# Spreading the head strips of q and k on TensorE instead of through DRAM, in a three-block transformer kernel

## The chip, the cores and the metric

The kernel runs on one core of one Trainium2 chip. The metric is the device time of one execution in microseconds, as the median of the runs shown. Everything is float32; some products take operands rounded to the format fp32r.

## The reference

`x` is 8 x 256 tokens of 128 features (2048 tokens). The layer is

```python
x = x + 0.5 * ffn(layernorm(x))          # round 0
x = x + attn(layernorm(x))               # retention, 8 heads
x = x + 0.5 * ffn(layernorm(x))          # round 1

# ffn(x): softmax attention with H = 16 heads of DK = 8, then a routed MLP
h = LN(x); q, k, v = split(h @ w_qkv + b_qkv)
o = softmax(q k^T / sqrt(8)) v           # per sequence of 256, per head
x = x + o @ w_o + b_o
h = LN(x); logits = h @ gate_w + gate_b  # top 2 of 8 experts, softmax weights
return x + sum over the two experts of weight * (relu(h W1 + b1) W2 + b2)
```

The change is in the softmax attention of `ffn`, which runs twice.

## The kernel before, in words

**Stages.** Each engine runs the same list (`run`): the attention of round 0, its experts, retention, the attention of round 1, its experts. Attention works on chunks of 512 tokens (two sequences); four chunks are a round. I call them the first to eighth chunk (n = 0 to 7). A chunk has eight steps s = 0 to 7: a step is one sequence and four of the sixteen heads. `head` runs ahead of the first chunk of a round, `tail` behind the last one. The order of the work on each engine is written out by hand; engines meet by semaphores, and each engine's queue is in order.

**Strips.** A head has only 8 features. The scores (L1268, `scores`) are products over 32 rows: strip j of 32 partitions holds the 8 rows of a head's q in high part, high part again, low part, and 8 rows for the maximum; k has high, low, high, and a row of ones. So high and low parts of the fp32r split are multiplied in one product. To get from the projection to strips, rows must move between partitions and be repeated. Before, ScalarE writes `hi` (L1042), VectorE `low` (L687), SyncE stores both in DRAM (L421, L422), waits, and loads twelve pieces of 32 rows for q into `qs` and twelve for k into `ks` (L427); the ones and zeros come by DMA once a round (L414). GpSimd rounds the strips to fp32r, `qp` (L523) and `kp` (L525), in sixteen casts of 128x256 a chunk, in `round_rows`: each waits until the old chunk's step with the same s has used its part.

**A step.** TensorE turns the negated row maxima (L1250); VectorE adds them to q (`qm`, L758); TensorE makes the first pair of heads' scores of the next step (L1268), the transposed scores with the maximum subtracted (L1284), this step's extra, the value products of the step before (L1304), the second pair's scores and transposed scores, the transpose of the step before's output (L1312), and the first value products. VectorE takes maxima from PSUM (L705, `biggest`), twice a step; ScalarE the exponentials (L1092), twice a step, and copies the output (`ou`, L1055); VectorE divides (`weigh`, L696 and L698, writing `o_tm`), and the next L1250 waits for this.

**Extras.** One projection or transposition per step shares PSUM bank 5: for the next chunk HT (transpose of z, L1222) in step 0, Q and K (L1237) in steps 3 and 4, V (L1242) in step 7; for the chunk before OT in 1, X1P (L1324, `attended`) in 2, H2T in 5, LOGITS (L1338) in 6. VectorE's norms stand behind `weigh` at the end of steps: stats2 in 2, rows2 (L727) and the residual's `xn` (L681) in 3, the statistics of chunk n+2 (L654) in 5, its rows z (L670) in 7. GpSimd's part of a norm is a chain of seven small instructions (`pre`, L484 to L502).

**Head.** GpSimd's `head` casts all sixteen pieces, then runs `pre` for the next chunk. VectorE's `head` makes the low parts, the statistics and z of the next chunk, and only then the first two maxima. SyncE's queue holds, in this order, the weight loads (`ident`, `vec`, `wqk`, `wv`, `wo`, `bo_bc`), the rest of x, the strips of chunk 0, and the bulk loads (experts, retention).

**Retention** (L1529 to L1576) has its own written order; in its last chunk, at step u = 3, GpSimd runs `PoolFfn.pre(NCH)` for round 1.

Of the kernel before, what the change touches and what calls it, by code (L numbers as in the profile page):

```python
# [16 lines left out]
P = 128  # L17
SEQ = 256
# [16 lines left out]
GNW, GNB, G1, L1B, G2, L2B, BV, BQK = 0, 8, 16, 17, 18, 19, 20, 21  # L35
# [12 lines left out]
def constants(NT):  # L48
# [9 lines left out]
    for h in range(HR):  # L58
# [6 lines left out]
    aug = np.zeros((2, DK, GA * CH), np.float32)  # L65
    aug[1, 0] = 1.0
# [5 lines left out]
        "c_decay": dec.astype(np.float32).reshape(P, HR * 3 * P), "c_aug": aug,  # L72
# [4 lines left out]
def laid_out(w):  # L77
# [5 lines left out]
    def tiles(v):  # L83

        return v.reshape(-1, P, v.shape[1]).transpose(2, 0, 1)

    qkv, bias = w["L0_ffn_w_qkv"], w["L0_ffn_b_qkv"]
# [8 lines left out]
        "vec": np.concatenate(gn + ln + [bias[2 * D:, None]] + [by_strip(bias[None, k * D:(k + 1) * D]).T for k in range(2)], 1),  # L96
# [6 lines left out]
def build(nc, a, out):  # L103
# [6 lines left out]
    with ctx:  # L110
# [3 lines left out]
        def sg(name, per):  # L114
# [10 lines left out]
        vec = sb("vec", [P, 23])  # L125
# [24 lines left out]
        rows = sb("rows", [P, NT, D])  # L150
        ws = sb("ws", [P, 3, WROW])
# [39 lines left out]
        xn = sb("xn", [P, CT, D])  # L191
        hT = sb("hT", [P, CH])
        hi = sb("hi", [P, 2, CH], F32R)
        low = sb("low", [P, 2, CH])
        qs = sb("qs", [P, GA, CH])
        ks = sb("ks", [P, GA, CH])
        qp = sb("qp", [P, GA, CH], F32R)
        kp = sb("kp", [P, GA, CH], F32R)
# [33 lines left out]
        qk_d = [nc.dram_tensor("qk%d" % k, [2, P, CH], F32, kind="Internal").ap() for k in range(2)]  # L232
# [8 lines left out]
        aug = sg("aug", 128)  # L241
        f = {k: sg("f_" + k, v) for k, v in dict(
            stat=8, rstd=1, xn=4, z=4, xnb=1, hTp=1, hT=1, qkp=2, hi=2, low=2, bounce_q=32, bounce_k=32, strip_q=192, strip_k=192, rounded=16, vps=1, vaug=1,
# [75 lines left out]
        HT, Q, K, V = 0, 3, 4, 7  # L319
        OT, X1P, H2T, LOGITS = 1, 2, 5, 6  # L320
        FIRST_BANK = {HT: 0, Q: 6, K: 7, V: 1}

        def extra_bank(e_n, slot, first):
            return FIRST_BANK[slot] if first else 5

# [83 lines left out]
        class SpFfn:  # L409
            @staticmethod  # L410
            def fixed_rows(e):
                for k, strips in enumerate((qs, ks)):
                    for j in range(4):
                        e.dma_start(strips[32 * j + AUG:32 * j + 32, :, :], a["c_aug"][k].rearrange("d (g t) -> d g t", g=GA)).then_inc(aug.sem, 16)  # L414

            @staticmethod
            def strips(e, n):

                for k, (dst, bounced, strip) in enumerate(((qs, f["bounce_q"], f["strip_q"]), (ks, f["bounce_k"], f["strip_k"]))):
                    e.wait_ge(f["low"].sem, f["low"](n, k + 1))  # L420
                    e.dma_start(qk_d[k][0], hi[:, k, :].bitcast(F32)).then_inc(bounced.sem, 16)  # L421
                    e.dma_start(qk_d[k][1], low[:, k, :]).then_inc(bounced.sem, 16)  # L422
                    wait_earlier(e, f["rounded"], n, 0)
                    e.wait_ge(bounced.sem, bounced(n, 32))
                    for j in range(4):
                        for i, part in enumerate(((0, 0, 1), (0, 1, 0))[k]):
                            e.dma_start(dst[32 * j + 8 * i:32 * j + 8 * i + 8, :, :],  # L427
                                        qk_d[k][part, 32 * j:32 * j + 32, :].rearrange("(d g) t -> d g t", g=GA)).then_inc(strip.sem, 16)

# [5 lines left out]
        def _(e):  # L435
# [6 lines left out]
            SpFfn.fixed_rows(e)  # L442
            SpFfn.strips(e, 0)
# [15 lines left out]
            for n in range(1, NCH):  # L459
                SpFfn.strips(e, n)  # L460
# [4 lines left out]
            SpFfn.fixed_rows(e)  # L465
            SpFfn.strips(e, NCH)
            load_experts(e)
            for n in range(NCH + 1, 2 * NCH):
                SpFfn.strips(e, n)
# [1138 lines left out]
```

## Time and profile before

| | us |
|---|---|
| runs, median of 3 | 1116.16 (1112.97 to 1120.67) |
| the profiled execution | 1110.4 |
| its span, first to last instruction | 1108.2 |
| TensorE busy | 847.5 (76%) |
| VectorE busy | 615.8 (56%) |
| ScalarE busy | 465.9 (42%) |
| GpSimd busy | 384.3 (35%) |
| mean granted TensorE clock | 0.839 of 2.4 GHz |
| chain that ended last | TensorE 51%, VectorE 21%, issue 11%, GpSimd 8%, DMA 5% |

Times in the trace count from the first instruction. A row of the timeline gives the start, the time from the first start to the last end of a merged group, the engine (PE is TensorE, PEld its weight loads, DVE VectorE, ACT ScalarE, POOL GpSimd, SPq SyncE's queue), the line, what is written from what, and, in brackets, how long the engine stood idle ahead of it and what ended that. PEclk is the clock that TensorE was granted; 1.0 is 2.4 GHz and 0.5 is 1.2 GHz.

### The profile page before, as it was taken

The numbers are of one execution on the slowest core, as the hardware profiler recorded it, in microseconds if no ns is written. First come the engines' busy times: TensorE is split into PE (matmuls) and PEld (weight loads), VectorE is DVE, ScalarE is ACT, GpSimd is POOL, SyncE is SP. The second block draws the span as 40 slices with busy tenths as digits, with TensorE's granted clock in tenths as the row PEclk, the third lists the DMA queues.
The fourth block names the chain that finished last, engine by engine and source line by source line (L and its number), as shares of the span: only waits on it lengthen the run. The fifth ranks groups of instructions, "written<-read, shape, count | busy, mean of one in ns | idle before, by whom it ended". The sixth has DMA issues, their size and how long they took to land.

```text
span 1108.2 us, 17642 instructions
## 1 busy us (share of the span) xinstructions
PE 847.5 (76%) x5718; PEld 621.5 (56%) x5718; DVE 615.8 (56%) x1594; ACT 465.9 (42%) x1026; POOL 384.3 (35%) x578
## 2 busy tenths in 40 slices
PE   2087888998799958999999887049686869869990
PEld 1044444554699836777878765024343435469990
DVE  1065757556355646787888653036374645635562
ACT  1043444434377623554555533014243533437760
POOL 2303030206064173566666642020303020606415
PEclk8567989779699977898999977558698987879995
DMA  5783030301133221110111100542122130113322
GB/s 125 216 273 77 24 73 25 71 1 39 33 100 96 71 76 39 39 38 1 39 39 39 39 1 13 112 161 59 37 51 46 34 62 1 39 32 99 96 70 77
DMA packets 58265, 71.12 MB, mean 64 GB/s; under 512 B 9152, under 2 KB 45760, under 8 KB 56256
## 3 DMA queue, kind: packets, MB, share of 16 engines
q1 hardware_dynamic: 54080, 61.60, 22.1%
q0 software_dynamic: 4096, 8.40, 2.6%
q8 instruction: 47, 0.77, 0.3%
q14 instruction: 42, 0.34, 0.1%
HBM read 38.90 MB, written 22.68 MB: 56 GB/s over the span
## 4 chain that ended last, share of the span: by engine, by line
PE 51%; DVE 21%; issue 11%; POOL 8%; DMA 5%; ACT 2%; SPq 2%; DVEq 0%; POOLq 0%; ACTq 0%
PE ps L1462 8%; PE ps L1472 7%; PE ps L1304 7%; DVE msp L705 5%; PE ps L1284 3%; PE ps L1268 3%; PE ps L1529 3%; POOL rows L579 3%; PE ps L1555 2%; DMA qk<-low 2%; PE ps L1543 2%; DVE swap L958 2%; DMA ks<-qk 2%; PE ps L1222 2%; SPq L427 2%
## 5 line engine op out<-in xcount | busy, mean ns | idle before, releaser
L1092 ACT ACTIVATE pt<-ps 128x1024 f32<-128x1024 f32 x128 | 131.0, 1023 | 301.8 <-PE ps L1284 301.8
L705 DVE TENSOR_REDUCE msp<-ps 128x4 f32<-128x1024 f32 x128 | 156.4, 1223 | 125.2 <-PE ps L1268 124.9
L1304 PE MATMUL ps<-pt,vaug 128*32 128x256 f32 x1024 | 161.4, 444 | 0.0
L1268 PE MATMUL ps<-kp,qp 32*128 32x256 f32 x512 | 72.5, 372 | 92.6 <-POOL kp L525 60.8
L1152 ACT ACTIVATE hid<-ps,ws 128x128 f32<-128x128 f32 x368 | 104.9, 368 | 46.8 <-PE ps L1462 46.8
L1268 PEld LDWEIGHTS ps<-kp,qp 32*128 32x128 f32 x512 | 44.0, 216 | 137.5 <-issue 99.7
L1462 PE MATMUL ps<-hTe,ws 128*128 128x128 f32 x736 | 102.1, 283 | 5.2 <-DVE ws L892 3.3
L1472 PE MATMUL ps<-ws,hid 128*128 128x128 f32 x736 | 97.6, 275 | 0.7 <-ACT hid L1152 0.7
L1462 PEld LDWEIGHTS ps<-hTe,ws 128*128 128x128 f32 x736 | 91.7, 196 | 7.8 <-issue 4.7
L892 DVE COPY ws<-wpack 128x1156 f32 x92 | 71.8, 781 | 40.3 <-DVE osb L901 38.4
L563 POOL DMA_INDIRECT xs<-rows,sidx x64 | 68.3, 1067 | 68.6 <-DVE sidx L877 49.9
L1304 PEld LDWEIGHTS ps<-pt,vaug 128*32 128x32 f32 x1024 | 56.2, 121 | 62.6 <-issue 42.1
L1472 PEld LDWEIGHTS ps<-ws,hid 128*128 128x128 f32 x736 | 89.6, 192 | 1.1 <-ACT hid L1152 1.1
L579 POOL DMA_INDIRECT rows<-os,sidx x64 | 65.0, 1016 | 67.8 <-DMA os<-osb 35.2
L1194 ACT ACTIVATE oh<-ps,ors 128x128 f32<-128x128 f32 x128 | 51.5, 454 | 81.4 <-DVE ors L999 81.4
L1284 PE MATMUL ps<-qm,kp 32*128 32x256 f32 x512 | 64.8, 331 | 27.0 <-DVE qm L758 26.9
L1284 PEld LDWEIGHTS ps<-qm,kp 32*128 32x128 f32 x512 | 46.8, 214 | 38.5 <-issue 36.8
L1555 PE MATMUL ps<-qr,kr 64*128 64x256 f32 x128 | 47.7, 455 | 11.3 <-DVE kr L964 11.3
L1250 PE MATMUL ps<-ident,msp 128*128 128x128 f32 x128 | 30.3, 324 | 32.4 <-DVE msp L705 23.2
L525 POOL CAST kp<-ks 128x256 fp32r<-128x256 f32 x64 | 25.7, 401 | 80.4 <-DMA ks<-qk 80.4
L670 DVE TENSOR_SCALAR z<-x_sb,mv,r 128x128 f32<-128x128 f32 x32 | 8.9, 340 | 79.1 <-POOL r L502 79.1
L523 POOL CAST qp<-qs 128x256 fp32r<-128x256 f32 x64 | 25.6, 401 | 77.1 <-DMA qs<-qk 67.8
(151 smaller groups left out, 1650.1 us busy)
## 6 DMA issues: line engine op xcount, KB each, us to landing
wpack<-in_wmoe SPq DMA_DIRECT2D x2, 4112.0 KB, 19.5
qs<-qk SPq DMA_DIRECT2D x96, 64.0 KB
ks<-qk SPq DMA_DIRECT2D x96, 64.0 KB
xt<-xs SPq DMA_DIRECT2D x92, 64.0 KB, 1.9
os<-osb SPq DMA_DIRECT2D x92, 64.0 KB, 1.5
qk<-hi SPq DMA_DIRECT2D x16, 256.0 KB, 2.7
qk<-low SPq DMA_DIRECT2D x16, 256.0 KB, 6.0
swap<-qr SPq DMA_DIRECT2D x32, 128.0 KB
```

What stands on the lines that cost most here:

```text
L563: e.indirect_dma_start(xs_d[g], bass.IndirectOffsetOnAxis(ap=sidx[:, g, k, i:i + 1], axis=0), rows[:, GT * g + i, :], None).then_inc(m["sc ...
L579: e.indirect_dma_start(rows[:, GT * k + i, :], None, os_d[g], bass.IndirectOffsetOnAxis(ap=sidx[:, g, k, i:i + 1], axis=0)).then_inc(gathe ...
L705: e.tensor_reduce(msp[:, s % 2, :, 64 * pr + AUG:64 * pr + AUG + 33:32].rearrange("p q j -> p j q"), ps[:, score_banks(2 * s + pr), :].rea ...
L892: e.tensor_copy(ws[:, k % 3, :].unsqueeze(1), wpack[:, bass.ds(x, 1), :]).then_inc(m["ws"].sem, 1)
L1092: e.activation(pt[:, u % 2, :, :], ps[:, 2:4, :], ACT.Exp, scale=float(DK) ** -0.5).then_inc(f["pexp"].sem, 1)
L1152: e.activation(hid[:, t % 2, i, :], ps[:, t % 2, i * P:(i + 1) * P], ACT.Relu, bias=ws[:, k % 3, WB1 + i:WB1 + i + 1]).then_inc(m["hid"].s ...
L1268: last = e.matmul(bank[:, jj, q * SEQ:(q + 1) * SEQ], qp[j:j + 32, g, lo + q * P:lo + (q + 1) * P], kp[j:j + 32, g, lo:lo + SEQ], start=Tr ...
L1284: last = e.matmul(ps[:, 2 + jj, q * SEQ:(q + 1) * SEQ], kp[j:j + 32, g, lo + q * P:lo + (q + 1) * P], qm[j:j + 32, s % 2, :], start=True, ...
L1304: last = e.matmul(ps[32 * j:32 * j + 32, 4, 0:SEQ], vaug[:, n % 2, at:at + 32], pt[:, u % 2, jj, k * SEQ:(k + 1) * SEQ], start=(k == 0), s ...
L1462: last = e.matmul(ps[:, t % 2, i * P:(i + 1) * P], ws[:, k % 3, i * P:(i + 1) * P], hTe[:, t % 2, :], start=True, stop=True)
L1472: last = e.matmul(ps[:, 2 + t % 2, 0:D], hid[:, t % 2, i, :], ws[:, k % 3, WW2 + i * D:WW2 + (i + 1) * D], start=(i == 0), stop=(i == FT - 1))
L1555: e.matmul(ps[:, u % 2, 0:SEQ], qkr[1][j:j + DR, bb, hp, 0:P], qkr[0][j:j + DR, bb, hp, :], start=True, stop=True)
```

## The change

`qs`, `ks`, the DRAM buffers and SyncE's part (`SpFfn`) are removed. A tensor `sel` of zero-one matrices, in the memory of the experts' `ws`, is built by GpSimd from the identity: one memset of 2048 columns and six copies of 128 columns, ahead of everything in round 0 (behind the wait for the six weight loads) and behind `pre(NCH)` in retention for round 1. For each of q and k and each of the four groups, two products of 128x512 (`sel` with hi, `sel` with low) add up a whole strip tile in PSUM. ScalarE (in the head, VectorE for k) takes it out with a bias that holds the row of ones, rounding it to fp32r. In steps 3 to 6 two such tiles a step go through banks 0 and 1, behind the second transposed scores; the next step's scores wait for ScalarE's evacuation. In the head eight tiles go through banks 2, 3 and 5. `qp`, `kp` and `xn` have two buffers by chunk. The extras Q and X1P change places (2 and 3); `xn` is made in step 0, the statistics of n+2 in step 1, z of n+2 in step 2, stats2 in 3, rows2 in 4, halved in 5. GpSimd's `head` is only `pre`.

```diff
-        HT, Q, K, V = 0, 3, 4, 7
-        OT, X1P, H2T, LOGITS = 1, 2, 5, 6
+        HT, Q, K, V = 0, 2, 4, 7
+        OT, X1P, H2T, LOGITS = 1, 3, 5, 6
+        SPREAD = {3: ((0, 0), (0, 1)), 4: ((0, 2), (0, 3)), 5: ((1, 0), (1, 1)), 6: ((1, 2), (1, 3))}
+        FIRST_SPREAD = tuple((k, g) for g in range(GA) for k in range(2))
...
-            SpFfn.fixed_rows(e)
-            SpFfn.strips(e, 0)
...
         class PoolFfn:
+            def selections(e, rnd):
+                e.memset(sel[:].bitcast(F32), 0.0).then_inc(picks.sem, 1)
+                e.wait_ge(picks.sem, picks(rnd, 1))
+                columns = ident[:].rearrange("p (j d g) -> p g j d", d=DK, g=GA)
+                for k, part, i in ((0, 0, 0), (0, 0, 1), (0, 1, 2), (1, 0, 0), (1, 0, 2), (1, 1, 1)):
+                    e.tensor_copy(sel[:, k, part, :, :].rearrange("p g (j i d) -> p g j i d", i=4, d=DK)[:, :, :, i, :], columns).then_inc(picks.sem, 1)
...
             def head(e, n):
-                for s in range(8):
-                    PoolFfn.round_rows(e, n, s)
                 PoolFfn.pre(e, n + 1)
...
             def steps(e, n):
...
-                if not closes(n):
-                    for s in range(8):
-                        PoolFfn.round_rows(e, n + 1, s)
...
                     if u == 3 and not after:
                         PoolFfn.pre(e, NCH)
+                        PoolFfn.selections(e, 1)
...
+            e.wait_ge(ld["w"], 16 * NLD_W)
+            PoolFfn.selections(e, 0)
             run(e, PoolFfn, PoolMoe, PoolRet)
...
(VectorE, head, behind low_part)
+                for i, (k, g) in enumerate(FIRST_SPREAD):
+                    if k:
+                        e.wait_ge(f["spread"].sem, f["spread"](n, i + 1))
+                        e.tensor_scalar(kp[:, n % 2, g, :], ps[:, first_spread_bank(i), :], vec[:, BAUG + 1:BAUG + 2], None, ALU.add).then_inc(f["strip_k"].sem, 1)
...
(ScalarE)
+            def strip(e, n, i, k, g, bank):
+                e.wait_ge(f["spread"].sem, f["spread"](n, i + 1))
+                dst, done = ((qp, f["strip_q"]), (kp, f["strip_k"]))[k]
+                e.activation(dst[:, n % 2, g, :], ps[:, bank, :], ACT.Identity, bias=vec[:, BAUG + k:BAUG + k + 1]).then_inc(done.sem, 1)
...
                     grown(2 * s + 1)
+                    if new is not None:
+                        for i, (k, g) in enumerate(SPREAD.get(s, ())):
+                            ActFfn.strip(e, new, GA * k + g, k, g, i)
...
(TensorE)
+            def spread(e, n, k, g, bank):
+                for part, src in enumerate((hi, low)):
+                    last = e.matmul(ps[:, bank, :], sel[:, k, part, g, :], src[:, k, :], start=(part == 0), stop=(part == 1))
+                last.then_inc(f["spread"].sem, 1)
...
                     PeFfn.maxima_t(e, n, s)
+                    if new is not None and s - 1 in SPREAD:
+                        k, g = SPREAD[s - 1][1]
+                        evacuated = (f["strip_q"], f["strip_k"])[k]
+                        e.wait_ge(evacuated.sem, evacuated(new, g + 1))
...
                     PeFfn.scores_t(e, n, s, 1)
+                    if new is not None and s in SPREAD:
+                        e.wait_ge(f["smax"].sem, f["smax"](ahead[0], 2 * ahead[1] + 1))
+                        for i, (k, g) in enumerate(SPREAD[s]):
+                            e.wait_ge(f["low"].sem, f["low"](new, k + 1))
+                            PeFfn.spread(e, new, k, g, i)
                     PeFfn.extra_done(e, n, s)
```

## Rows read from the trace of the kernel before

**Rows 1.** Windows: head of round 0, second and fifth chunk

```profile
core 0: us, PE busy (x) PEld busy (x) DVE busy (x) ACT busy (x) POOL busy (x), PEclk, DMA share, GB/s
0.00:58.20 58.20, 7.63 (x26) 4.85 (x26) 8.63 (x30) 4.24 (x6) 14.78 (x40) 0.68 0.71 180
112.70:166.60 53.90, 45.89 (x326) 25.89 (x328) 34.09 (x86) 22.98 (x31) 11.08 (x26) 0.91 0.22 50
736.00:793.00 57.00, 45.42 (x272) 24.47 (x274) 27.05 (x50) 20.39 (x25) 8.93 (x22) 0.71 0.22 47
```

**Rows 2.** Timeline of the head of round 0

```profile
17.23 0.75 DVE L687 SCALAR_TENSOR_TENSOR low<-ps,vec,hi 128x512 f32<-128x512 f32 x1 [0.95 <-ACT hi L1042]
...
45.29 0.40 POOL L525 CAST kp<-ks 128x256 fp32r<-128x256 f32 x1 [14.07 <-DMA ks<-qk]
...
54.80 1.11 DVE L670 TENSOR_SCALAR z<-x_sb,mv,r 128x128 f32<-128x128 f32 x4 [35.52 <-POOL r L502]
...
58.24 0.69 PE L1250 MATMUL ps<-ident,msp 128*128 128x128 f32 x2 [11.60 <-DVE msp L705]
```

**Rows 3.** DMA issues (KB, us to landing) and GpSimd's timeline in the same head

```profile
bo_bc<-in_L_ffn_b_o SPq DMA_DIRECT2D x1, 64.0 KB, 5.0
...
0.75 1.83 POOL L643 MEMSET vaug<- 128x2080 f32 x1
...
3.64 0.43 SPq L440 DMA_DIRECT2D bo_bc<-in_L_ffn_b_o  x1
...
50.60 0.19 POOL L484 TENSOR_SCALAR ln_t<-mv 128x4 f32<-128x4 f32 x1
...
54.49 0.20 POOL L502 TENSOR_TENSOR r<-r,ln_t 128x4 f32<-128x4 f32 x1 [0.18 <-POOL ln_t L499]
```

**Rows 4.** Timeline of the head of round 1

```profile
690.93 1.61 DVE L687 SCALAR_TENSOR_TENSOR low<-ps,vec,hi 128x512 f32<-128x512 f32 x2 [2.79 <-ACT hi L1042]
...
736.14 0.69 PE L1250 MATMUL ps<-ident,msp 128*128 128x128 f32 x2 [11.65 <-DVE msp L705]
```

**Rows 5.** Groups: the scores' idle time; waits; windows: step 7 of the fifth chunk

```profile
L1268 PE MATMUL ps<-kp,qp 32*128 32x256 f32 x512 | 72.5, 372 | 92.6 <-POOL kp L525 60.8 <-issue 31.8
...
789.12 0.79 PE L1268 MATMUL ps<-kp,qp 32*128 32x256 f32 x4 [9.44 <-POOL kp L525]
...
779.28:797.76 18.48, 9.04 (x44) 5.25 (x44) 4.24 (x9) 3.03 (x4) 5.75 (x17) 0.58 0.21 36
```

**Rows 6.** Timeline of step 5 of the seventh chunk, at full clock

```profile
890.98 1.23 DVE L705 TENSOR_REDUCE msp<-ps 128x4 f32<-128x1024 f32 x1 [1.46 <-PE ps L1268]
...
891.22 1.02 ACT L1092 ACTIVATE pt<-ps 128x1024 f32<-128x1024 f32 x1 [0.27 <-PE ps L1284]
...
891.48 1.06 PE L1304 MATMUL ps<-pt,vaug 128*32 128x256 f32 x8
...
892.36 0.22 DVE L698 TENSOR_TENSOR o_tm<-ps,rec 128x64 f32<-128x64 f32 x1
...
892.73 0.41 PE L1250 MATMUL ps<-ident,msp 128*128 128x128 f32 x2 [0.19 <-DVE o_tm L698]
```

**Rows 7.** Chain of work, retention: three fp32r products of 128x512, twice

```profile
609.49 0.70 PE ps L1543 x3
...
643.57 1.58 PE ps L1543 x3
```

**Rows 8.** Groups: evacuation to fp32r; windows and timeline: step 4, seventh chunk

```profile
L1042 ACT ACTIVATE hi<-ps,vec 128x512 fp32r<-128x512 f32 x16 | 11.0, 687 | 5.0 <-PE ps L1237 4.6
...
880.26:887.41 7.15, 5.42 (x38) 2.65 (x39) 5.79 (x15) 3.12 (x4) 1.26 (x1) 1.00 0.52 115
...
882.08 0.41 DVE L758 TENSOR_TENSOR qm<-ps,qp 128x256 fp32r<-128x256 f32 x1
```

**Rows 9.** Chain of work: GpSimd in the last chunk of retention

```profile
626.63 0.53 POOL ln_t L484
...
631.43 0.70 POOL yT L626
```

More of the change, by code:

```diff
@@ L95, in laid_out @@
         "wqk": np.stack([by_strip(qkv[:, k * D:(k + 1) * D]) for k in range(2)], 1), "wv": qkv[:, 2 * D:],
-        "vec": np.concatenate(gn + ln + [bias[2 * D:, None]] + [by_strip(bias[None, k * D:(k + 1) * D]).T for k in range(2)], 1),
+        "vec": np.concatenate(gn + ln + [bias[2 * D:, None]] + [by_strip(bias[None, k * D:(k + 1) * D]).T for k in range(2)] + [aug], 1),
         "wmoe": np.concatenate([w1, b1, w2], 2),
@@ L190, in build @@
         scope[0] = ffn_only
-        xn = sb("xn", [P, CT, D])
+        xn = sb("xn", [P, 2, CT, D])
         hT = sb("hT", [P, CH])
         hi = sb("hi", [P, 2, CH], F32R)
[L194 to L198, printed above, removed]
+        low = sb("low", [P, 2, CH], F32R)
+        qp = sb("qp", [P, 2, GA, CH], F32R)
+        kp = sb("kp", [P, 2, GA, CH], F32R)
         qm = sb("qm", [P, 2, SEQ], F32R)
@@ L240, in build @@
         bob = sg("bob", 0)
-        aug = sg("aug", 128)
+        picks = sg("picks", 7)
         f = {k: sg("f_" + k, v) for k, v in dict(
-            stat=8, rstd=1, xn=4, z=4, xnb=1, hTp=1, hT=1, qkp=2, hi=2, low=2, bounce_q=32, bounce_k=32, strip_q=192, strip_k=192, rounded=16, vps=1, vaug=1,
+            stat=8, rstd=1, xn=4, z=4, xnb=1, hTp=1, hT=1, qkp=2, hi=2, low=2, spread=8, strip_q=4, strip_k=4, vps=1, vaug=1,
             s_ps=16, smax=16, mTp=8, qm=8, st_ps=16, pexp=16, pv=16, ou=8, oqp=8, rec=8, o_tm=8, oTp=1, oT=1,
@@ L407, in steps @@
                         planned(e, SpRet, c, u, gap, before, after)
[L409 to L428, printed above, removed]
         def load_experts(e):
@@ L1082, in head @@
                 ActFfn.value_rows(e, n, True)
+                for i, (k, g) in enumerate(FIRST_SPREAD):
+                    if not k:
+                        ActFfn.strip(e, n, i, k, g, first_spread_bank(i))
             @staticmethod
@@ L1258, in scores @@
                 u = 2 * s + pr
-                if u == 0 and opens(n):
+                if opens(n) and u == 0:
                     e.wait_ge(f["vaug"].sem, f["vaug"](n, 1))
-                if pr == 0:
-                    e.wait_ge(f["rounded"].sem, f["rounded"](n, 2 * s + 2))
+                    e.wait_ge(f["strip_q"].sem, f["strip_q"](n, GA))
+                    e.wait_ge(f["strip_k"].sem, f["strip_k"](n, GA))
                 wait_earlier(e, f["smax"], n, u - 1)
@@ L1267, in scores @@
                         j = 32 * (2 * pr + jj)
-                        last = e.matmul(bank[:, jj, q * SEQ:(q + 1) * SEQ], qp[j:j + 32, g, lo + q * P:lo + (q + 1) * P],
-                                        kp[j:j + 32, g, lo:lo + SEQ], start=True, stop=True)
+                        last = e.matmul(bank[:, jj, q * SEQ:(q + 1) * SEQ], qp[j:j + 32, n % 2, g, lo + q * P:lo + (q + 1) * P],
+                                        kp[j:j + 32, n % 2, g, lo:lo + SEQ], start=True, stop=True)
                 last.then_inc(f["s_ps"].sem, 1)
@@ L1353, in head @@
                 PeFfn.value_rows(e, n, True)
+                e.wait_ge(picks.sem, picks(n // NCH, 7))
+                e.wait_ge(f["low"].sem, f["low"](n, 2))
+                for i, (k, g) in enumerate(FIRST_SPREAD):
+                    if i >= 3:
+                        before_k, before_g = FIRST_SPREAD[i - 3]
+                        evacuated = (f["strip_q"], f["strip_k"])[before_k]
+                        e.wait_ge(evacuated.sem, evacuated(n, before_g + 1))
+                    PeFfn.spread(e, n, k, g, first_spread_bank(i))
                 PeFfn.scores(e, n, 0, 0)
```

77 lines of the change are left out of this document (34 added, 43 removed).

## The prediction

> **What bounds the kernel now.** I read the windows first [rows 1]. The stretch up to 58.2 us, ahead of the first attention step, has TensorE busy for 7.63 us; DMA is busy for 0.71 of it. The second and the fifth chunk show TensorE busy for four fifths of their time or more and no other engine near it: inside a chunk TensorE sets the pace, or the short ring TensorE, VectorE, TensorE. So there are two kinds of place: attention steps where TensorE is full, and places where it stands still.
>
> The timeline of the first head says why it stands still [rows 2]. The second low part is done at 17.98, and the last strip of k is rounded on GpSimd only from 45.29, after two trips through DRAM. Then comes something that the diff's title doesn't say: the next chunk's rows z start at 54.80, because GpSimd's statistics chain is queued behind the 16 rounding casts, and VectorE's first two maxima are queued behind z. The first transposed maxima come at 58.24. The second head is the same: low parts done at 692.54, first transposed maxima at 736.14 [rows 4].
>
> At the six other chunk changes the scores of the next chunk wait in step 7 for the rounded k strips. All idle time of TensorE ahead of the scores is 92.6 us; 27.8 of it is the first head, 31.8 the second, so 33.0 us belong to the six changes (the longest 9.44) [rows 5].
>
> **The change, part by part.** *Chunk changes.* The strips of chunk n+1 are ready in steps 3 to 6 of chunk n and nothing in step 7 waits for DMA. The 33.0 us go. Behind each gap the clock is granted at the lower level for a while: the fifth chunk's step 7 lasts 18.48 us with TensorE busy for 9.04 of them at a mean clock of 0.58 [rows 5], against some 6.7 for the same work at full clock (5.3 for a step like that of rows 6, as the starts of L1250 give it, and 1.4 for the value product). Over the six I count 6.5 us of this. Gain 39.5 us (33 if the clock falls as often anyway).
>
> *Spreads in the steps.* Per chunk change 16 products of 128x512 in fp32r, four in each of steps 3 to 6, 24 such steps in all. The trace has three products of this form in a row: 0.70 us at 2.4 GHz, 1.58 us at 1.2 GHz, so 0.23 or 0.53 each, 0.93 or 2.1 us a step [rows 7]. Do they lie on the path? In a step at full clock [rows 6] TensorE is through with the value products at 892.54, and VectorE's o_tm, which the next transposed maxima wait for, at 892.58: the two are level. Four products ahead of the transpose of ou push TensorE by 0.93; reciprocal and o_tm start only when the maximum ends at 892.2, so part of it is slack; I take 0.65 at full clock (0.35 where VectorE has a tail behind o_tm, 0.93 as the other end) and all of 2.1 at the lower one. The chunks are granted 0.71 to 0.91 [rows 1]; I take 0.84, which means a third of the time at 1.2 GHz. 0.68 x 0.65 + 0.32 x 2.1 = 1.1 us a step, 27 us in all; ends 10 and 50.
>
> *Strips out of PSUM.* ScalarE gets two evacuations of 128x512 in each of these steps, 0.69 us each by the row of hi [rows 8], behind the second exponential; TensorE's next scores wait for both. In rows 6 that exponential ends at 892.24, so the strips end at 893.62. Without them the scores would start 0.34 behind the transposed maxima of 892.73, at 893.07, and, with 0.65 to 0.93 of spreads, at 893.7 to 894.0: covered, but by 0.1 to 0.4 us only. Price nothing; if the cover is gone, the overlap lost is on the path in each of 24 steps. Behind the waiting scores stand all of TensorE's products, VectorE's maxima and the exponentials. The wait of the spreads for the first maximum costs nothing: it is over about when TensorE gets to the second scores.
>
> *GpSimd and SP.* 128 casts (51 us) leave GpSimd, which has time, except in the heads (below). SP loses 240 DMA issues; loads go out 30 us earlier, and what needs them (weights of the gate, rw_in) has landed.
>
> *Normalizations to steps 0 to 2.* Now rows2 and xn stand together behind o_tm in step 3, 2.2 us; qm of step 4 starts only at 882.08, 1.8 behind the step's start, and the transposed scores behind it, so step 4 lasts 7.15 us (880.26 to 887.41) instead of about 5.7 for this extra [rows 8]. A single tail of 1.1 to 1.3 us costs some 0.5. After the change every one of steps 0 to 4 has one tail: 1.0 gained in step 4 and about 0.5 behind step 7, 0.5 to 1 lost before. Four us over eight chunks, bounds -4 and 8. GpSimd's chain for z of n+2 has a whole step of 5.3 for its 4.1 us.
>
> *First head.* GpSimd now waits for the six weight loads, builds the selections, and only then runs the chain for chunk 0. The last of these loads is issued at 3.64 and lands 5.0 later, 8.7 [rows 3]. A memset of 2048 columns, 1.8 (2080 take 1.83), and six copies of 128x128; half a cast of 0.40 or a bit more, 0.3 each: done at 12.5. The chain is 50.60 to 54.69, 4.1 us: 16.6, where it ended at 9.3. All of the head is 7.4 later: low parts at 25.4. Sixteen products at the lower clock, 8.4: 33.8; last strip 34.6; statistics 1.2 and bias 0.3: 36.1; the chain, no longer behind casts, 4.4 with its signals: 40.5; z 1.1, two maxima 2.4: 44.1 for 58.24. Gain 14; 8 if loads or copies are slower, 20 if the clock is up. What is late next is that chain.
>
> *Second head.* Low parts at 692.54, spreads 4.4 (full clock, paced by evacuations), last strip 697.7, statistics 698.9, chain 703.3, z 704.4, maxima 706.8 for 736.14: gain 29, with the lower clock 25.
>
> *Selections for the second round.* They are put behind GpSimd's statistics chain in the last retention chunk, and the chain of work runs right there, from 626.63 on GpSimd to the gate product at 631.43 [rows 9]. So the memset and the six copies, 3.6 us, are on the path: loss 4, bounds 1 and 7.
>
> **Sum**: 39.5 - 27 + 4 + 14 + 29 - 4 = 55.5 us. From the profiled execution (1110.4, span 1108.2) that is 1055; the runs' median is 5.8 higher, which gives 1061. I take 1057, between the two bases.
>
> **Rivals.** (1) *The clock holds.* Low clock in the chunks follows stillness: the second and third step behind a head take 7.5 us, the same steps later about 5.3. The forecast counts only 6.5 us for this. The eight chunks have some 480 us at a mean clock of about 0.82 (0.71 to 0.91) [rows 1], so 175 us at the low level, 33 of them gaps: some 140 remain. If denser steps win back half of these, at 2.2 in 7.5 us, it is 20 us and cheaper spreads, 6 more: 1057 - 26 = 1031. Against it: the clock also falls inside chunks without a gap, as in the three-product rows of retention. The Trainium skill (TensorE: Matmul & The Clock Gate, Part 1) says that the throttled state is the default and activity releases it; by that rule this rival would be likelier, and the windows agree that far (0.50 to 0.68 where TensorE is idle).
>
> (2) *Heads give less.* The selection build and the earlier bulk loads both stand ahead of chunk 0's chain. If the sixth load lands 4 us later, the copies take 0.8 instead of 0.3 each (3 us, twice), and the spreads of the second head run at the low clock (4), the gain is 14 less: 1071.
>
> (3) *Slower: the strips become TensorE's wait.* One mechanism: the two strips stand in ScalarE's queue behind the evacuation of ou and the second exponential, and the scores of the next step stand behind them. If nothing of it overlapped, a step would grow by spreads 2.1, exponential 1.02, strips 1.38, evacuation 0.38, 4.9 us, 117 over 24 steps instead of 27: 1057 + 90 = 1147. It turns the sign from (55.5 + 27) / 24 = 3.4 us a step on. Against: the exponential starts as the second transposed scores end, so it runs beside the spreads [rows 6], and ScalarE is busy for 22.98 of the 53.90 us of the second chunk [rows 1].
>
> **Chances.** Forecast 0.62, rival 1 0.16, rival 2 0.16, rival 3 0.06 (most of it between no change and slower). A measurement of this kernel tells about 1% from no change. Faster by over 1% (below 1105): 0.93; within 1%: 0.03; slower: 0.04. Range 1030 to 1085: low end rival 1; high end rival 2 with spreads that cost 12 more.
>
> **What would show it.** First transposed maxima near 44 us; in the second head about 30 us after the first projections (before: 47). No idle time ahead of the scores in step 7. Steps 3 to 6 at full clock 0.4 to 1 us longer than the same extra before. TensorE busy for 16 x 8 more fp32r products. In retention a hole on TensorE of 3 to 5 us near the last chunk's fourth step. Wrong would be: TensorE waiting for ScalarE's strips by more than 0.5 us a step, a first head that ends past 50, or a chunk of the first round longer than its 54 us.

## The result, and the profile after

The changed kernel takes 1011.4 us as the median of ten runs (1007.16 to 1014.90), the kernel before 1114.6 beside it; the ratio is 0.914 (95% interval 0.909 to 0.918). Ratios go by the fast executions alone, those within 1.5% of the fastest of the same kernel; five of before's ten here, and three of the four of norms_back_2 further down, were slower, so a ratio need not be the quotient of two medians (here 0.907). The forecast was 1057, the range 1030 to 1085. So the sign was right, and the time is 19 us below the low end.

The profiled execution took 1011.86 us, span 1009.8, where before had 1108.2. The page's busy times and groups (out<-in xcount | busy, mean ns | idle before, releaser):

```profile
PE 837.6 (83%) x5846; PEld 621.4 (62%) x5846; DVE 621.5 (62%) x1602; ACT 498.6 (49%) x1082; POOL 348.5 (35%) x464
...
L1278 PE MATMUL ps<-qm,kp 32*128 32x256 f32 x512 | 60.5, 311 | 24.6 <-DVE qm L732 24.3
L1262 PE MATMUL ps<-kp,qp 32*128 32x256 f32 x512 | 66.0, 340 | 2.0 <-DVE kp L715 2.0
```

The scores (now L1262) waited for 92.6 us [rows 5] and now wait for 2.0; nothing waits for ScalarE's strips. What is left inside the chunks is the second scores' wait for VectorE's `qm`. The four windows of after that answer to [rows 1] and [rows 4]: first head, second chunk, the end of the second head, fifth chunk.

```profile
core 0: us, PE busy (x) PEld busy (x) DVE busy (x) ACT busy (x) POOL busy (x), PEclk, DMA share, GB/s
0.00:40.35 40.35, 11.40 (x43) 7.05 (x43) 11.64 (x34) 6.99 (x10) 13.10 (x31) 0.94 0.95 324
91.95:141.30 49.35, 45.74 (x344) 26.58 (x345) 34.78 (x91) 27.78 (x39) 5.48 (x10) 1.00 0.00 1
656.76:674.72 17.96, 7.67 (x37) 4.68 (x37) 9.13 (x20) 4.72 (x7) 3.00 (x7) 0.78 0.72 265
674.72:720.82 46.10, 43.58 (x311) 24.59 (x311) 29.92 (x56) 26.40 (x35) 4.27 (x8) 0.94 0.00 1
```

The second chunk was granted 1.00 for 0.91, the fifth 0.94 for 0.71. Where the 98.4 us of the span went, between the first transposed maxima of each chunk (L1250, now L1244):

```
stretch                          before   after   gain   predicted
first head                        58.24   40.35   17.9   14
chunks 1, 2, 3                   163.00  149.58   13.4   } 15.5 for the six
chunks 5, 6, 7                   178.21  145.63   32.6   }  (39.5 - 27, + 3 of the 4)
chunks 4 and 8, seven steps each  93.59   87.89    5.7   1
second head, from projection      47.09   17.96   29.1   29
all else                                          -0.3   -4
```

The second head came out as worked out, the first 4 us better. 30 us of the miss lie in the six chunks that hold a spread. Over the eight chunks, time at 1.2 GHz (each window's time x (1 - its mean clock) x 2) was 148.7 us before and is 40.5 after, and TensorE's idle time fell from 66.7 to 28.2.

The first head in the timeline (start, us; in brackets the idle time before and what ended it), from GpSimd, VectorE and TensorE:

```profile
9.06 1.80 POOL L457 MEMSET sel<- 128x2048 f32 x1 [5.34 <-DMA bo_bc<-in_L_ffn_b_o]
10.93 2.13 POOL L461 CAST sel<-ident 128x128 fp32r<-128x128 f32 x6
...
26.15 0.48 PE L1236 MATMUL ps<-hi,sel 128*128 128x512 f32 x1 [0.33 <-DVE low L657]
26.47 0.39 PE L1236 MATMUL ps<-low,sel 128*128 128x512 f32 x1
...
30.46 0.75 DVE L715 TENSOR_SCALAR kp<-ps,vec 128x512 fp32r<-128x512 f32 x1 [0.30 <-PE ps L1236]
...
36.91 1.12 DVE L640 TENSOR_SCALAR z<-x_sb,mv,r 128x128 f32<-128x128 f32 x4 [4.40 <-POOL r L487]
...
40.35 0.69 PE L1244 MATMUL ps<-ident,msp 128*128 128x128 f32 x2 [8.48 <-DVE msp L675]
```

The six loads land by 9.06 (I had 8.7), the copies end at 13.06 (12.5), and the spreads of this head run at full clock, 4.3 us for sixteen where I had 8.4: that is the 4 us between 40.35 and 44.1. What is late now is the statistics chain of the next chunk with z behind it, as said.

### The profile page after: what moved, and what is told of

The parts are those of the page before. It is cut to its first block, busy times and chain, and to the rows that moved or that the text cites. A ratio compares the mean times of both kernels' runs of the same rounds, so it can differ in the third digit from the quotient of the medians.

```text
span 1009.8 us, 17533 instructions
## 1 busy us (share of the span) xinstructions
PE 837.6 (83%) x5846; PEld 621.4 (62%) x5846; DVE 621.5 (62%) x1602; ACT 498.6 (49%) x1082; POOL 348.5 (35%) x464
## 4 chain that ended last, share of the span: by engine, by line
PE 58%; DVE 23%; issue 7%; POOL 7%; ACT 3%; DMA 1%; DVEq 0%; SPq 0%; POOLq 0%; ACTq 0%
PE ps L1474 8%; PE ps L1484 8%; PE ps L1298 8%; DVE msp L675 4%; PE ps L1278 4%; PE ps L1236 3%; PE ps L1541 3%; PE ps L1262 3%; POOL rows L546 3%; PE ps L1567 3%; PE ps L1555 2%; DVE qm L732 2%; DVE swap L932 2%; PE ps L1224 2%; PE ps L1209 2%
## 5 line engine op out<-in xcount | busy, mean ns | idle before, releaser
L1298 PE MATMUL ps<-pt,vaug 128*32 128x256 f32 x1024 | 143.6, 404 | 0.0
L1298 PEld LDWEIGHTS ps<-pt,vaug 128*32 128x32 f32 x1024 | 52.4, 112 | 54.7 <-issue 23.5
L508 POOL TENSOR_TENSOR xn<-xn,bo_bc 128x512 f32<-128x512 f32 x8 | 10.2, 1274 | 218.0 <-DVE xn L651 218.0
L1278 PE MATMUL ps<-qm,kp 32*128 32x256 f32 x512 | 60.5, 311 | 24.6 <-DVE qm L732 24.3
L1262 PE MATMUL ps<-kp,qp 32*128 32x256 f32 x512 | 66.0, 340 | 2.0 <-DVE kp L715 2.0
L1278 PEld LDWEIGHTS ps<-qm,kp 32*128 32x128 f32 x512 | 42.6, 194 | 37.0 <-issue 35.5
L1262 PEld LDWEIGHTS ps<-kp,qp 32*128 32x128 f32 x512 | 39.3, 192 | 41.0 <-issue 35.4
L875 DVE TENSOR_TENSOR osb<-ps,ws 128x128 f32<-128x128 f32 x92 | 26.7, 290 | 43.2 <-PE ps L1484 41.6
L593 POOL TENSOR_TENSOR yT<-on,sg 128x256 f32<-128x256 f32 x64 | 50.4, 787 | 2.1 <-ACT on L1189 2.1
L583 POOL TENSOR_SCALAR ors<-omv 128x2 f32<-128x2 f32 x64 | 19.3, 302 | 91.7 <-issue 73.9
```

The lines of the kernel that those rows point to most:

```text
L1262: last = e.matmul(bank[:, jj, q * SEQ:(q + 1) * SEQ], qp[j:j + 32, n % 2, g, lo + q * P:lo + (q + 1) * P], kp[j:j + 32, n % 2, g, lo:lo + ...
L1278: last = e.matmul(ps[:, 2 + jj, q * SEQ:(q + 1) * SEQ], kp[j:j + 32, n % 2, g, lo + q * P:lo + (q + 1) * P], qm[j:j + 32, s % 2, :], start ...
L1298: last = e.matmul(ps[32 * j:32 * j + 32, 4, 0:SEQ], vaug[:, n % 2, at:at + 32], pt[:, u % 2, jj, k * SEQ:(k + 1) * SEQ], start=(k == 0), s ...
```

## The experiments

The runs were made in four sets, each with the kernel before beside it. Ratios are to before in the same set, with 95% intervals; its median there was 1115.2, 1115.6, 1110.5 and 1110.8. Low-clock time is worked out as above, from the windows of the eight chunks. Step lists are the starts of the transposed maxima, in us.

### First set of runs: which part of the change gives what

The question was what stands behind the 46 us that the forecast missed: the strips' way through PSUM, the order of the extras and normalizations, or the clock.

**order_only**: the new order (Q in step 2, X1P in 3, `xn` in 0, statistics in 1, z in 2, two buffers of `xn`, GpSimd's `rstd` last), strips still through DRAM.

```diff
-        HT, Q, K, V = 0, 3, 4, 7
-        OT, X1P, H2T, LOGITS = 1, 2, 5, 6
+        HT, Q, K, V = 0, 2, 4, 7
+        OT, X1P, H2T, LOGITS = 1, 3, 5, 6
...
+                    if s == 0:
+                        DveFfn.residual(e, n)
+                    if s == 1 and n % NCH < NCH - 2:
+                        DveFfn.stats(e, n + 2)
+                    if s == 2 and n % NCH < NCH - 2:
+                        DveFfn.rows(e, n + 2)
```

> The kernel before with the new order of extras and norms alone (Q in step 2, X1P in 3, xn in 0, statistics and z of n+2 in 1 and 2, rows2 in 4); the strips still go through DRAM. Theory A (the clock made the surplus: low clock follows a TensorE that stands still, and the change removed the standing): the waits for strips stay, so the clock stays at 0.83 to 0.86; step 4 loses about 1 us in each chunk, q's strips start a step earlier, k's don't: gain 4 to 10 us. Rival B (the new order, not the clock, is the surplus): gain 25 to 40 us, chunks of the first round near 50 us.

Measured 1071.2, ratio 0.959 (0.956 to 0.963): 44 us of the 104 without a single spread. Step 7 of the sixth and seventh chunk went from 15.40 and 15.90 us to 6.52 and 9.42 (that of the first three chunks did not get shorter: 14.17, 10.04 and 11.04 us for 11.56, 10.01 and 8.08), and the low-clock time of the chunks from 148.7 to 88.2 us.

**norms_back**: the changed kernel with its normalizations put back to steps 3, 5 and 7 (`rows2` stays in step 4).

```diff
-                    if s == 0:
-                        DveFfn.residual(e, n)
-                    if s == 1 and n % NCH < NCH - 2:
-                        DveFfn.stats(e, n + 2)
-                    if s == 2 and n % NCH < NCH - 2:
-                        DveFfn.rows(e, n + 2)
...
+                    if s == 3:
+                        DveFfn.residual(e, n)
+                    if s == 5 and n % NCH < NCH - 2:
+                        DveFfn.stats(e, n + 2)
...
+                    if s == 7 and n % NCH < NCH - 2:
+                        DveFfn.rows(e, n + 2)
```

> The changed kernel with the norms' places of before (xn in step 3, statistics of n+2 in 5, z in 7; GpSimd's order with them); spreads, Q in 2, X1P in 3 stay. Theory A: TensorE is still dense, clock stays above 0.9, and the tails cost 0.5 to 1 us in some steps: 1014 to 1022 us. Rival B: it loses most of the surplus, 1035 or more.

Measured 1037.6, ratio 0.930 (0.923 to 0.937): the place of the normalizations is worth 26 us, not 4. The low-clock time of the chunks is 95.4 us for 40.5 of after; half the difference is 27 us, while TensorE's idle time in the chunks is 32.2 for 28.2. The second chunk's step 4 in the timeline and in a window:

```profile
117.33 0.50 PE L1262 MATMUL ps<-kp,qp 32*128 32x256 f32 x4
119.13 0.50 PE L1278 MATMUL ps<-qm,kp 32*128 32x256 f32 x4 [1.29 <-DVE qm L732]
119.56 2.07 PE L1224 MATMUL ps<-hT,wqk 128*128 128x512 f32 x2
...
core 0: us, PE busy (x) PEld busy (x) DVE busy (x) ACT busy (x) POOL busy (x), PEclk, DMA share, GB/s
116.97:126.21 9.24, 7.95 (x44) 3.78 (x42) 5.97 (x18) 4.28 (x6) 2.49 (x3) 0.82 0.00 1
```

TensorE stands for 1.29 us because `qm` is behind `rows2` on VectorE; behind the stall a pair of projection products takes 2.07 us where it takes 1.12 at full clock, the window's mean clock is 0.82, and the step lasts 9.24 us for after's 6.64.

**chain_first**: the kernel before, GpSimd's `pre` ahead of its rounding casts in the head.

```diff
             def head(e, n):
+                PoolFfn.pre(e, n + 1)
                 for s in range(8):
                     PoolFfn.round_rows(e, n, s)
-                PoolFfn.pre(e, n + 1)
```

> The kernel before with one thing changed: in a head GpSimd runs the statistics chain ahead of its sixteen casts instead of behind them. If the head's last stretch (45.8 to 58.2) is this queueing, as the prediction read it, z comes long before the strips, the maxima follow the first scores at once, and each head is 9 to 10 us shorter: gain 17 to 20 us. If something else holds the maxima, gain under 5.

Measured 1098.7, ratio 0.985 (0.981 to 0.988); the first transposed maxima at 47.59 for 58.24. In the second head they come 40.25 us behind the first projection for 47.09. I had expected 9 to 10 in each head; it is 10.7 and 6.8. So 17.5 of the 47 us of the heads (16.5 by the medians) come from one line of queue order, and need no new way of spreading.

**filled**: the kernel before, with unread products of `wqk` and `hT` in the places where TensorE waits: the heads (where 18 more stand ahead of the first maxima) and step 7 of each chunk that is followed by another, but for the third.

```diff
+                for _ in range(56 if n else 48):
+                    e.matmul(ps[:, 0, :], wqk[:, 0, :], hT[:], start=True, stop=True)
...
+                    if s == 7 and not closes(n):
+                        for _ in range((6, 4, 0, 0, 16, 14, 14)[n]):
+                            e.matmul(ps[:, 0, :], wqk[:, 0, :], hT[:], start=True, stop=True)
```

> The kernel before with products that nobody reads put into TensorE's queue where it waits for strips (48 or 56 of 128x512 in a head, 18 ahead of the first maxima, 4 to 16 in step 7). The waits stay as long as they are. Theory A: the clock stays up through the waits and after them, low-clock time in the chunks falls by half or more, gain 10 to 30 us though work was added. Rival B, and rival C (low clock has nothing to do with the waits): no gain, or a loss of 0 to 10 us, granted clock in the chunks behind the waits as before.

Measured 1158.8, ratio 1.037 (1.032 to 1.042). A fill was f32, two instructions of 0.44 us each (36 in 15.72 us), more than I had reckoned, and lengthened the waits that it was to fill: no price of the clock comes out of the total. It shows one thing: behind a filled wait the fifth chunk's first three steps took 4.27, 4.76 and 4.73 us for 6.07, 7.51 and 7.50 in before, while step 4 of the sixth and seventh chunk took 8.72 (7.14 and 7.15 in before). The low clock inside a chunk doesn't come from its beginning alone.

### Second set: the price of a spread, and the heads

**spread_half** leaves out the product with the low part (the strips hold no low part); **spread_double** makes each pair twice.

```diff
-                for part, src in enumerate((hi, low)):
-                    last = e.matmul(ps[:, bank, :], sel[:, k, part, g, :], src[:, k, :], start=(part == 0), stop=(part == 1))
+                last = e.matmul(ps[:, bank, :], sel[:, k, 0, g, :], hi[:, k, :], start=True, stop=True)
```

> The changed kernel with half of the spread products: only the high parts are spread, the products with low and their selections are left out, so the low rows of the strips stay zero. Theory A: a spread product costs 0.1 to 0.2 us each at full clock, part of it in slack, and 48 in the steps and 16 in the heads go: 6 to 12 us faster than the changed kernel, clock as high. Rival D (the spreads keep the clock up and pay for themselves): the clock falls in the chunks and the time stays within 3 us or rises.

> The changed kernel with each spread made twice over (the second pair overwrites the first), 128 more products. At full clock 0.23 us each and no slack left for them: 96 in the steps, 22 us, and 32 in the heads, 5 to 7: 25 to 30 us slower than the changed kernel (1036 to 1041). The prediction's price, 1.1 us for four products at a mixed clock, would give 33 us. Rival D: under 15.

Halved: 1008.9 (0.902, 0.897 to 0.907), 3 us by the medians, more by the ratios (0.914 for after). Doubled: 1038.7 (0.930, 0.925 to 0.936), 27 us for 128 products more. Third chunk, steps 3 to 6: halved 6.07, 6.18, 5.66, 6.00; after 6.55, 6.62, 6.11, 6.45; doubled 7.49, 7.56, 7.06, 7.38. So two more products a step cost 0.45, four more 0.94: once TensorE is the later one, a spread product costs its full 0.23. Over six chunks the half is up to 11 us by these steps. The medians show a quarter of it; the profiled execution had more low-clock time (58.5 us for 40.5), and half of that difference is 9.0.

**sel_in_head** builds the selections in the head of each round; **sel_stats** takes the chain off the path as well: VectorE's statistics of the next chunk ahead of the low parts, z behind the first two maxima.

```diff
             def head(e, n):
+                if n == 0:
+                    e.wait_ge(ld["w"], 16 * NLD_W)
+                PoolFfn.selections(e, n // NCH)
                 PoolFfn.pre(e, n + 1)
...
-                        PoolFfn.selections(e, 1)
...
+                DveFfn.stats(e, n + 1)
                 DveFfn.low_part(e, n, 0, True)
...
-                DveFfn.pre(e, n + 1)
                 DveFfn.biggest(e, n, 0, 0)
                 DveFfn.biggest(e, n, 0, 1)
+                DveFfn.rows(e, n + 1)
```

> The changed kernel with the selections built in the head, ahead of the next chunk's chain, in both rounds: in round 0 behind the chain of chunk 0, in round 1 while TensorE is at retention's last output products. If the build is on the path where it stands, the first head gets shorter by 4 us and retention's last chunk by 1 to 4: 1003 to 1007 us. If it is covered there, no change.

> As sel_in_head, and VectorE makes the next chunk's statistics ahead of the low parts and its z behind the first two maxima, so that GpSimd's chain runs beside the spreads. The chain of 4.1 us and z of 1.1 leave the path in both heads, statistics of 1.3 come onto it or not: another 6 to 11 us, 994 to 1000 us. If the spreads or something else is late next, less than 4.

1004.9 (0.898, 0.894 to 0.903) and 993.5 (0.888, 0.885 to 0.892); the first transposed maxima at 33.78 and 27.94 for 40.35. Both times are near what was expected. In sel_stats the maxima follow the scores and z follows them:

```profile
25.53 2.36 DVE L675 TENSOR_REDUCE msp<-ps 128x4 f32<-128x1024 f32 x2 [0.49 <-PE ps L1264]
27.80 1.11 DVE L640 TENSOR_SCALAR z<-x_sb,mv,r 128x128 f32<-128x128 f32 x4
```

This is the best version of the study, 18 us below the changed kernel.

### Third set: why the order gives so much

**xn_only**: the kernel before with `residual` alone moved from step 3 to 0 (two buffers of `xn`). **swap_only**: the kernel before with Q and X1P exchanged (`rows2`, which works on X1P's result, moves from step 3 to 4 with it).

```diff
-                    if s == 3:
+                    if s == 0:
                         DveFfn.residual(e, n)
```

> The kernel before with one thing moved: xn in step 0 instead of behind rows2 in step 3 (two buffers for xn). By the tails alone this is worth about 1 us a chunk, 8 us. Theory A2: the stall of 1.54 us in step 4 goes from each chunk, the clock behind it holds, so 15 to 30 us: 1085 to 1100. If only the tail counts: 1105 to 1110.

> The kernel before with Q in step 2, X1P in 3 and rows2 and halved in 4, xn, statistics and z where they were: order_only without the moved norms. Two norms still stand together, now in step 3 (stats2 and xn), so a stall as in norms_back remains. Theory A2: 1095 to 1110 us. If the earlier projection of q is what made order_only's 44 us, 1071 to 1080.

xn_only measured 1116.7 (1.004, 0.999 to 1.010): my expectation failed. Step 4 of the second chunk did fall, from 7.15 to 6.13 us, but step 7 of the first three chunks grew to 15.15, 15.42 and 13.63 us from 11.56, 10.01 and 8.08, and the scores waited 101.8 us where they had waited 92.6:

```profile
L1269 PE MATMUL ps<-kp,qp 32*128 32x256 f32 x512 | 72.1, 370 | 101.8 <-POOL kp L525 70.7
```

As long as strips travel through DRAM, step 7 ends when they arrive. Of the 1.0 us saved in step 4 of the second chunk only 0.3 reached k's store, which stands behind q's twelve loads in the queue (5.16 us behind the step's start for 5.48 in before); the rest is waited for in step 7. (That step 7 grew by more than was saved I can't explain.) swap_only measured 1090.9 (0.982, 0.973 to 0.990, so 11 to 30 us), and the scores' idle time fell to 78.2. The DMA queue's own timeline shows what changed. Before, seventh chunk: q's twelve loads are issued at 881.35, k is stored behind them at 885.73, and its loads are issued only at 894.42:

```profile
881.35 4.01 SPq L427 DMA_DIRECT2D qs<-qk  x12
885.73 0.34 SPq L421 DMA_DIRECT2D qk<-hi  x1
...
894.42 4.01 SPq L427 DMA_DIRECT2D ks<-qk  x12
```

and in swap_only, where q's loads went a step earlier, 2.76 us behind k's store:

```profile
869.85 0.34 SPq L421 DMA_DIRECT2D qk<-hi  x1
...
872.61 4.00 SPq L427 DMA_DIRECT2D ks<-qk  x12
```

So step 7 of the sixth and seventh chunk is 6.49 and 8.74 us here, as in order_only. In the second and third chunk k's loads also go out within 3.0 us of its store (6.4 and 6.5 in before), yet step 7 stays at 10.59 and 8.60 us; what holds it there these runs don't show. Of order_only's 44 us some 20 are this swap and 24 the normalizations.

**stall_filled**: norms_back with four unread fp32r products ahead of the first transposed scores of step 4, in the stall for `qm`.

```diff
+                    if new is not None and s == 4:
+                        for _ in range(4):
+                            e.matmul(ps[:, 6, :], sel[:, 0, 0, 0, :], hi[:, 0, :], start=True, stop=True)
                     PeFfn.scores_t(e, n, s, 0)
```

> The kernel norms_back with four products of 128x512 that nobody reads put into TensorE's queue in step 4 (not in a round's last chunk), where it stands still for 1.29 us because qm is late behind two norms. 24 x 0.93 us of work are added, nearly all of it into idle time. Theory A2 (the low clock in mid-chunk follows these stalls of 1.3 to 1.5 us; it is there that the old places of the norms cost 26 us): the clock stays up behind step 4, steps 4 of 9.24 us go back to 7.7, and the time falls by 5 to 15 us below norms_back's 1037.6. Rival: the clock falls for other reasons: no gain, or 0 to 5 us slower.

1031.3 (0.930, 0.921 to 0.939): by the ratio no different from norms_back. In the steps it is: all four middle chunks had step 4 in 7.65 to 7.68 us, none in 9.24. But their step 6 (8.66 twice) and steps 0 and 1 (8.07 and 7.50; 8.13 and 7.51) were still long, each behind a stall of its own. So the next runs filled these too.

### Fourth set: the stalls themselves

One theory: the 26 us of the normalizations are mostly the clock, which falls behind TensorE's stalls for `qm`. The other: they are the waits themselves. **all_filled**: norms_back with 48 unread products (24 in step 4, 12 in step 6, 12 in step 0).

```diff
+                    fill = 4 if s == 4 and new is not None else 3 if s == 6 and n % NCH < NCH - 2 else 3 if s == 0 and n % NCH in (1, 2) else 0
+                    for _ in range(fill):
+                        e.matmul(ps[:, 6, :], sel[:, 0, 0, 0, :], hi[:, 0, :], start=True, stop=True)
```

> The kernel norms_back with unread products in all three kinds of stall: four in step 4, three in step 6 (idle 0.87 us there behind the statistics of n+2) and three in step 0 (idle 0.85 to 1.24 behind z). Some 36 products are added. Theory A2 (the clock falls where TensorE stands still for 0.85 us or more inside a step, and not at 0.57): the mid-chunk low clock of chunks 2, 3, 6 and 7 goes, and the time is 10 to 20 us below norms_back in the same call, near 1015 to 1025. Rival: not below it by more than 3 us.

**norms_back_2** and **after_2** are norms_back and the changed kernel again, beside it.

> norms_back once more, to stand beside all_filled on the same chip: 1031 to 1045 us.

> The changed kernel itself, to stand beside after_stalled and norms_back_2 on the same chip: 1007 to 1015 us.

all_filled 1016.9 (0.915, 0.906 to 0.923); norms_back_2 1042.0 (its four executions 1018.6, 1039.7, 1044.3 and 1046.7, too wide for a ratio); after_2 1011.3 (0.908, 0.901 to 0.916). Work was added, and the median is 21 to 25 us lower. The total alone is weak evidence: the ratios of norms_back and all_filled, 0.930 and 0.915, have intervals that touch at 0.923, and the shortest execution of norms_back_2 was as short as all_filled's. The traces say more. The second chunk's step 4 of all_filled, as a window and in the timeline:

```profile
111.35:119.01 7.66, 7.49 (x48) 4.07 (x47) 5.94 (x18) 4.28 (x6) 2.50 (x3) 1.00 0.00 1
```

```profile
112.14 1.20 PE L1422 MATMUL ps<-hi,sel 128*128 128x512 f32 x4
113.52 0.50 PE L1278 MATMUL ps<-qm,kp 32*128 32x256 f32 x4 [0.17 <-DVE qm L732]
113.95 1.12 PE L1224 MATMUL ps<-hT,wqk 128*128 128x512 f32 x2
```

The stall of 1.29 us in norms_back's row has become 1.20 us of products and 0.17 of stall, the pair of projection products behind it takes 1.12 us for 2.07, and the step 7.66 for 9.24, all of it at full clock. The low-clock time of its chunks is 34.2 us for norms_back's 95.4. Chunk by chunk, in us (first transposed maxima to the next chunk's; seven steps of the fourth and eighth):

```
                     norms_back  its repeat  all_filled  after
chunks 2, 3, 6, 7       216.0       216.0       203.5    197.5
chunks 1, 5              94.9       101.8        93.8     97.7
chunks 4, 8              99.5        94.8        91.5     87.9
```

In the four middle chunks the two executions of norms_back agree, and the fills take 12.5 us off both. So there the theory of the clock holds, for these stalls as a group, and of the 18.5 us that the old places cost in these chunks 6 are left. The other 9 us between the profiled executions lie in chunks 4 and 8, where nothing was filled, and in 1 and 5; these sums differ by 5 to 7 us between the two executions of the same kernel, and the fills are not shown to have made them.

**after_stalled**: the changed kernel with three normalizations of 128x128, into a tile that nobody reads, in VectorE's tail of step 3.

```diff
+                    if s == 3 and new is not None:
+                        for t in range(3):
+                            e.tensor_scalar(spare[:, t, :], x_part(n % NCH, t), mv[:, n % 2, t, 0:1], r1[:, n % 2, t:t + 1], ALU.subtract, ALU.mult)
```

> The changed kernel with 0.84 us of VectorE work that nobody reads (three of 128x128 into a spare tile) at the end of step 3, not in a round's last chunk: the stall in step 4 grows from 0.57 to about 1.3 us. At full clock 6 x 0.8 = 5 us. Theory A2: the clock falls behind step 4 in some or all of these chunks, 2 to 4 us each, so 10 to 25 us slower than the changed kernel. Rival: 3 to 6 us.

1021.8 (0.918, 0.909 to 0.926), 10 us more. But the clock didn't fall where the stall was made: 1.05 us ahead of the transposed scores in all four middle chunks, and step 4 took 7.38 us in each, at full clock. Against after that is 0.74, 0.76, 0.46 and 0.76, and nothing in the first and fifth chunk: 2.7 us for the waits themselves. The rest lies at low clock, above all in the fifth and eighth chunk, 2.6 and 4.1 us longer (over all chunks 56.4 us of it for 40.5; half the difference is 7.9); whether the tails brought it there these runs don't show. A stall doesn't bring the clock down each time. Counted by steps in the four middle chunks: at 1.29 us (step 4) it fell in two of four chunks of norms_back and in four of four of its repeat; at 0.87 (step 6) in one and in both of two; at 1.05 in none of four; the kernel before has 1.54 in step 4 of these chunks, and only one of four lasted 9.06, the others 7.15. Nor does it take such a stall: in the changed kernel, seventh chunk, step 6 took 7.96 us for the third chunk's 6.45, at a mean clock of 0.79, and in it and the step ahead TensorE never stood for more than 0.22 us before a product. What decides in the single case stays open.

## Why the prediction missed

**Right.** The mechanism of the chunk changes: the scores' waits are gone and no strip is waited for; rival 3 (1147) never came near. The second head: 29.1 for 29. The full-clock price of the spreads: order_only and after differ only in how strips travel, and the third chunk's steps 3 to 6 went from 5.82, 6.18, 5.66, 5.72 to 6.55, 6.62, 6.11, 6.45, which is 2.35 a chunk (3.4 and 3.0 in the first and fifth) and 14 to 16 us in all, where the full-clock prices of 0.65 and 0.35 gave 1.4 to 2.6 a chunk.

**Missed, the clock of the spreads.** The step "I take 0.84, which means a third of the time at 1.2 GHz" took the clock of the kernel before for that of the kernel after. Four middle chunks now have 1.00, but for one step; the spreads cost 14 to 16 us, not 27. That is 11 to 13 of the 46 us. (The price at the lower clock was too high as well: of the three products of [rows 7] there, the last two start 0.43 us apart, not 0.53.)

**Missed, the size of the clock's recovery.** The term of 6.5 us counted the low clock behind the six gaps only. Rival 1 had the right mechanism, half of 140 us of low clock given back, and with 20 us it was still under-sized, though its 175 us at the low level are 148.7 by the windows: 108 us of low-clock time are gone, half of which is 54 us (part of it was waiting, counted already). That this was likely I had in the working: "the second and third step behind a head take 7.5 us, the same steps later about 5.3". I gave it 0.16.

**Missed, the normalizations.** "1.0 gained in step 4 and about 0.5 behind step 7, 0.5 to 1 lost before", 4 us with bounds -4 and 8, was step bookkeeping at full clock. There it was fair: all_filled, which has the old places and no more low clock than after (34.2 us for 40.5), is 5.5 us behind after, and its fills are up to 11 us of products. But the places decide how long TensorE stalls for `qm` in a step (1.29 before the move, 0.58 and less in the middle chunks after it), and behind the long ones the clock often fell. That is most of the 26 us of norms_back: 18.5 in the middle chunks, of which filling the stalls gave back 12.5, and the rest lies at low clock in the fourth and eighth, of which the repeat had less. These three terms overlap and don't add up to the miss of 46 term by term.

**Sizes in the heads.** First head 4 us better, because the sum priced the sixteen spreads at the lower clock, 8.4 us, and they took 4.3, at 0.23 each. The clock rose just ahead of them: the four projection products and the eight value products in front of them took twice and one and a half times what the same products take in the second head:

```profile
20.72 3.78 PE L1224 MATMUL ps<-hT,wqk 128*128 128x512 f32 x4 [0.53 <-ACT hT L1010]
24.29 1.53 PE L1229 MATMUL ps<-wv,hT 128*128 128x128 f32 x8
...
656.76 1.98 PE L1224 MATMUL ps<-hT,wqk 128*128 128x512 f32 x4 [0.93 <-ACT hT L1010]
658.58 1.05 PE L1229 MATMUL ps<-wv,hT 128*128 128x128 f32 x8
```

(PEclk stands at 1.00 in this stretch, and these rows contradict it; so the first head's 0.94 says too much.) The Trainium skill (TensorE: Matmul & The Clock Gate, Part 1) says that activity releases the throttle, and the trace agrees: the products run at full speed from 25.3 us on, behind 6.6 us in which TensorE was nearly always busy. One reading of the rows was off without harm: 45.29 [rows 2] is the first of k's eight casts in the head, not the last, which starts at 50.11. The selections of the second round did sit on GpSimd for 3.96 us between `r` and `yT`, as these rows of its timeline show, but the stretch from the same GpSimd instruction ahead of them (`ors`, at 623.99 and now at 590.55) to the second head's projection grew by 1.2 us only (65.06 to 66.21):

```profile
597.82 0.20 POOL L487 TENSOR_TENSOR r<-r,ln_t 128x4 f32<-128x4 f32 x1 [0.18 <-POOL ln_t L484]
597.96 1.81 POOL L457 MEMSET sel<- 128x2048 f32 x1
599.83 2.13 POOL L461 CAST sel<-ident 128x128 fp32r<-128x128 f32 x6
601.92 0.72 POOL L593 TENSOR_TENSOR yT<-on,sg 128x256 f32<-128x256 f32 x1
```

**The parts, as measured.** The medians of the runs, in us:

```
                         old normalizations    new normalizations
Q and X1P as before           1115 (before)
exchanged, through DRAM       1091 (swap_only)     1071 (order_only)
exchanged, spreads            1038 (norms_back)    1011 (after)
```

(`rows2` moves with the exchange in all three lower rows' kernels.) The exchange is worth some 20 to 24, the normalizations 20 to 26, the spreads 53 to 60, of which the heads are 47. In the chunks, then, the spreads on the new order give about 13 us beyond their own cost of 14.

## What to carry to other kernels

Where a profile shows a mean clock well under 1 in a stage that TensorE sets, don't carry that clock over to a version with fewer or shorter stalls: price the stage once at the old clock and once at full clock, and keep both in the range. A vector tail of about a microsecond that makes TensorE stand still can cost more behind it than it lasts; split such tails over steps, and look at the clock of several executions before calling one stall its cause. And before a transfer is replaced, look at whose queue the late instruction stands in: one moved line gave 16 us, and a microsecond saved ahead of a transfer that was itself queued gave nothing.

## What the runs showed of the hardware

48 unread products, placed mostly in stalls of 0.85 to 1.3 us, made the four middle chunks 12.5 us shorter (216.0 to 203.5), and the medians fell from 1037.6 and 1042.0 to 1016.9. The same stall in the same step was followed by the low clock in one chunk and not in another of one execution (norms_back, step 4 of the second and sixth chunk: 9.24 and 7.66 us behind 1.29 and 1.30), and in one execution and not in another (the seventh chunk's step 4: 7.66 and 10.77). Executions of norms_back spread from 1018.6 to 1046.7 while those of all_filled stay within 7 us. The Trainium skill (TensorE: Matmul & The Clock Gate, Part 1) calls the number of products at low clock behind the start of a kernel run-variable; these steps show such a spread in the middle of one.
